# Half the lags of an autocorrelation on TensorE, with the mirror image written by ScalarE

**Profiler page.** One profiled execution on the slowest core, in us unless ns is written; L12 is line 12 of the kernel. 1 busy time (PEld: TensorE's weight loads), 2 busy tenths in 40 slices (PEclk: granted clock), 3 DMA queues, 4 the chain that ended last, 5 costly groups with the idle time before them and its releaser, 6 DMA issues.

```text
span 2010.4 us, 32848 instructions
## 1 busy us (share of the span) xinstructions
PE 1959.8 (97%) x10906; PEld 1577.3 (78%) x10906; DVE 1595.9 (79%) x2979; ACT 1479.7 (74%) x2970; POOL 1230.8 (61%) x853
## 2 busy tenths in 40 slices
PE   7998999999999999999999999999999999999998
PEld 6574666677888888888888888888888888888877
DVE  7767899857778778788778787878787878787888
ACT  5244866557777878787878787878787878787776
POOL 5643777644656566666656666565666565656666
PEclk9999999999999999999999999999999999999999
DMA  5614322444434233433333333333333333433423
GB/s 206 187 51 144 108 85 94 149 154 126 131 102 132 93 132 96 129 112 127 118 118 119 105 119 105 119 120 111 125 115 112 116 109 115 155 117 108 135 96 122
DMA packets 114473, 242.01 MB, mean 120 GB/s; under 512 B 23681, under 2 KB 24705, under 8 KB 113794
## 3 DMA queue, kind: packets, MB, share of 16 engines
q1 hardware_dynamic: 110466, 227.32, 35.3%
q0 software_dynamic: 3840, 12.59, 2.2%
HBM read 227.01 MB, written 12.85 MB: 119 GB/s over the span
## 4 chain that ended last, share of the span: by engine, by line
PE 77%; DVE 1%; issue 0%; ACT 0%; DVEq 0%; ACTq 0%
PE s_ps L73 13%; PE s_ps L75 13%; PE s_ps L74 13%; PE s_ps L1845 6%; PE s_ps_o L73 6%; PE s_ps_o L75 6%; PE s_ps_o L74 6%; PE s_ps L1811 5%; PE s_ps L1853 4%; PE s_ps L1803 3%; PE s_ps L1829 1%; PE s_ps L1789 1%; DVE s_cv L2084 0%; PE s_ps L1795 0%; DVE s_state L2060 0%
## 5 line engine op out<-in xcount | busy, mean ns | idle before, releaser
L2262 POOL TENSOR_TENSOR w_lo<-w_raw,w_hi 128x1024 fp32r<-128x1024 f32 x142 | 339.8, 2398 | 534.9 <-ACT w_hi L1916 534.9
L73 PE MATMUL s_ps<-h_hi,w_hi 128*128 128x512 f32 x1152 | 462.9, 402 | 5.9 <-DVE s_hid L2089 4.3
L75 PE MATMUL s_ps<-h_hi,w_lo 128*128 128x512 f32 x1152 | 450.2, 391 | 0.0
L74 PE MATMUL s_ps<-h_lo,w_hi 128*128 128x512 f32 x1152 | 448.5, 389 | 0.0
L2084 DVE SCALAR_TENSOR_TENSOR s_cv<-s_ps,s_par,s_cv 128x511 f32<-128x511 f32 (+2 forms) x480 | 355.7, 744 | 14.8 <-ACT s_cv L1959 9.0
L2279 POOL TENSOR_TENSOR s_lm<-s_lm,s_cbt 128x512 f32<-128x512 f32 x256 | 326.0, 1295 | 12.5 <-ACT s_lm L1941 12.5
L1934 ACT ACTIVATE s_lm<-s_rows,s_steps 128x128 f32<-128x128 f32 x1024 | 312.4, 391 | 2.0 <-PE s_ps L1845 2.0
L1959 ACT ACTIVATE s_cv<-s_ps,s_par 128x512 f32<-128x512 f32 x160 | 124.4, 778 | 221.9 <-PE s_ps L75 221.9
L73 PEld LDWEIGHTS s_ps<-h_hi,w_hi 128*128 128x128 f32 x1152 | 216.5, 188 | 52.2 <-DVE s_hid L2089 5.3
L75 PEld LDWEIGHTS s_ps<-h_hi,w_lo 128*128 128x128 f32 x1152 | 216.2, 188 | 47.5
L74 PEld LDWEIGHTS s_ps<-h_lo,w_hi 128*128 128x128 f32 x1152 | 216.9, 188 | 41.1
(11 more groups left out here) (289 smaller groups left out, 4113.5 us busy)
## 6 DMA issues: line engine op xcount, KB each, us to landing
w_raw<-in_w_in SPq DMA_DIRECT2D x144, 512.0 KB, 3.6
s_rows<-acs_dram SPq DMA_DIRECT2D x256, 256.0 KB, 4.4
s_wo_raw<-in_w_out SPq DMA_DIRECT2D x128, 256.0 KB, 3.4
w_raw<-in_gu_q SPq DMA_DIRECT2D x14, 512.0 KB, 3.6
f_d_q<-in_d_q SPq DMA_DIRECT2D x28, 256.0 KB, 2.7
f_d_w<-in_d_s SPq DMA_DIRECT2D x28, 256.0 KB, 3.5
table<-shifted SPq DMA_DIRECT2D x16, 256.0 KB, 2.6
xs<-in_x SPq DMA_DIRECT2D x8, 256.0 KB, 6.1
```

The lines of the kernel that those rows point to most:

```text
L73: nc.tensor.matmul(dst, l_hi, r_hi, start=start, stop=False)
L74: nc.tensor.matmul(dst, l_hi, r_lo, start=False, stop=False)
L75: return nc.tensor.matmul(dst, l_lo, r_hi, start=False, stop=stop)
L2262: nc.gpsimd.tensor_tensor(w_lo[:, slot, :], w_raw[:, slot, :], w_hi[:, slot, :].bitcast(F32), ALU.subtract).then_inc(w_lo_ready, 1)
```

**Starting point.**

| | before |
|---|---|
| timed runs | 2016.41, 2019.86, 2019.89 us; median 2019.86 us |
| span of the profiled execution, first to last instruction | 2010.4 us |
| mean granted TensorE clock | 0.997 |
| busy: TensorE / VectorE / ScalarE / GpSimd | 97% / 79% / 74% / 61% |
| layer 0 | 0 to 194 us of the span |
| correlations of the first half on TensorE | 57.6 to 66.8 us |
| correlations of the second half on TensorE | 137.2 to 146.1 us |

**Task.**

```python
x = L0_attn_x                                   # (2, 512, 512)
xn = _layernorm(x, axis=-1)
# _L0_attn_ref(xn):
f = jnp.fft.rfft(xh, axis=-1)
corr = jnp.fft.irfft(f * jnp.conj(f), n=L, axis=-1)      # L = 512 lags
weights, delay = jax.lax.top_k(corr, 6)
tmp_corr = jax.nn.softmax(weights, axis=-1)
idx = (init_index + delay[..., None]) % L
s = jnp.sum(jnp.take_along_axis(xh, idx, axis=-1) * tmp_corr[..., None], axis=-2)
g = _silu(_L0_ffn_ref(xn, ...))                 # relu(up)^2, down; latent, expert, top-2 routing; layernorm
x = x + s * g
# layer 1: x = x + mixer(layernorm(x)) * silu(quantised_ffn(layernorm(x)))
```

**Patch.** The inverse transform's tables are cut from 512 to 258 columns (`LAGS`), so that each of the eight matmuls of a tile writes 258 columns, lags 0 to 257. ScalarE then writes lags 0 to 256 to a new SBUF tile `corr`, and lags 255 down to 1 once more, in reverse, as lags 257 to 511. VectorE's two maximum instructions read `corr` instead of PSUM. `corr` has two buffers; ScalarE waits for VectorE's index work of two tiles before. All four tiles' copies stand ahead of the four exponentials in ScalarE's program. In layer 1, a semaphore of GpSimd's `memset` is dropped, and VectorE waits instead for the semaphore of the cast that follows it on GpSimd.

```diff
--- before.py
+++ after.py
@@ -26,6 +26,7 @@
 LAT = 256
 KL = LAT // P
 NE = 8
+LAGS = D // 2 + 2
 
 HEADS = 128
 HP = 64
@@ -90,8 +91,9 @@
         upw_hi, upw_lo = sb("upw_hi", [P, KD, UP], F32R), sb("upw_lo", [P, KD, UP], F32R)
         fc1w_hi, fc1w_lo = sb("fc1w_hi", [P, KD, LAT], F32R), sb("fc1w_lo", [P, KD, LAT], F32R)
         gatew_hi, gatew_lo = sb("gatew_hi", [P, KD, NE], F32R), sb("gatew_lo", [P, KD, NE], F32R)
-        idft_hi, idft_lo = sb("idft_hi", [P, 2, D], F32R), sb("idft_lo", [P, 2, D], F32R)
-        nyq = sb("nyq", [1, D], F32R)
+        idft_hi, idft_lo = sb("idft_hi", [P, 2, LAGS], F32R), sb("idft_lo", [P, 2, LAGS], F32R)
+        nyq = sb("nyq", [1, LAGS], F32R)
+        corr = sb("corr", [P, 2, D])
         downw = sb("downw", [P, KU, D])
         moe = sb("moe", [P, KL, D])
         gamma = sb("gamma", [P, D])
@@ -114,11 +116,11 @@
         pair = raw[:, KD * UP + KD * D // 2:].rearrange("p (j n) -> p j n", j=2)
         flat = mixed[:].rearrange("p a d -> p (a d)")
         fc1w = flat[:, 0:KD * LAT].rearrange("p (k n) -> p k n", k=KD)
-        idft = flat[:, KD * LAT:].rearrange("p (k n) -> p k n", k=2)
+        idft = flat[:, KD * LAT:KD * LAT + 2 * LAGS].rearrange("p (k n) -> p k n", k=2)
         fc2w = flat[:, 0:KL * D].rearrange("p (k n) -> p k n", k=KL)
         expT = raw[:, KD * UP:KD * UP + KL * LAT].rearrange("p (k n) -> p k n", k=KL)
         gatew = raw[:, KD * UP + KD * D // 2 + D + 2 * NE:][:, 0:KD * NE].rearrange("p (k n) -> p k n", k=KD)
-        nyq_raw = routed[0:1, 0, :]
+        nyq_raw = routed[0:1, 0, 0:LAGS]
         logT = routed[0:NE, 1, :]
         stats = sb("stats", [P, 2, 6])
         mv = sb("mv", [P, NT, 2])
@@ -165,6 +167,7 @@
         pe_d = sem("pe_d")
         dve_took = sem("dve_took")
         squared = sem("squared")
+        corr_ready = sem("corr_ready")
         topk_ready = sem("topk_ready")
         gathered = [sem(f"gathered{i}") for i in range(2)]
         mixed_ready = sem("mixed_ready")
@@ -327,10 +330,10 @@
                     turn(dve_took, i)
                     c = slice(t * P, (t + 1) * P)
                     for j in range(2):
-                        three_passes(nc, ps_d[:, i % 4, :], pw_hi[:, j, c], pw_lo[:, j, c],
+                        three_passes(nc, ps_d[:, i % 4, 0:LAGS], pw_hi[:, j, c], pw_lo[:, j, c],
                                      idft_hi[:, j, :], idft_lo[:, j, :], j == 0, False)
-                    nc.tensor.matmul(ps_d[:, i % 4, :], pn_hi[:, c], nyq[:], start=False, stop=False)
-                    nc.tensor.matmul(ps_d[:, i % 4, :], pn_lo[:, c], nyq[:], start=False,
+                    nc.tensor.matmul(ps_d[:, i % 4, 0:LAGS], pn_hi[:, c], nyq[:], start=False, stop=False)
+                    nc.tensor.matmul(ps_d[:, i % 4, 0:LAGS], pn_lo[:, c], nyq[:], start=False,
                                      stop=True).then_inc(pe_d, 1)
 
                 pe.wait_ge(squared, (n + 1) * KU)
@@ -413,6 +416,19 @@
             def act_scores(n):
                 act.wait_ge(pe_d, d_log(n) + 1)
                 nc.scalar.activation(logT, ps_d[0:NE, d_log(n) % 4, :], ACT.Copy).then_inc(route_ready, 1)
+
+            def act_corr(n):
+
+                half = D // 2
+                for t in range(TB):
+                    i, g = d_corr(n, t), n * TB + t
+                    act.wait_ge(pe_d, i + 1)
+                    if g >= 2:
+
+                        act.wait_ge(topk_ready, g - 1)
+                    nc.scalar.activation(corr[:, g % 2, 0:half + 1], ps_d[:, i % 4, 0:half + 1], ACT.Copy)
+                    nc.scalar.activation(corr[:, g % 2, half + 1:], ps_d[:, i % 4, half - 1:0:-1],
+                                         ACT.Copy).then_inc(corr_ready, 1)
 
             def act_latent(n):
                 for m in range(KL):
@@ -478,6 +494,7 @@
                     for m in range(KL):
                         act.wait_ge(pe_a, a_moe(m) + 1)
                         nc.scalar.activation(moe[:, m, :], ps_a[:, a_moe(m) % 4, :], ACT.Copy).then_inc(act_took, 1)
+                act_corr(n)
                 for t in range(TB):
                     g = n * TB + t
 
@@ -681,9 +698,9 @@
                     tokens(n)
                 for t in range(TB):
                     g, i = n * TB + t, d_corr(n, t)
-                    dve.wait_ge(pe_d, i + 1)
-                    link(nc.vector.max(top[:, g, :], ps_d[:, i % 4, :]))
-                    nc.vector.max_index(delay[:, g % 2, :], top[:, g, :], ps_d[:, i % 4, :]).then_inc(dve_took, 1)
+                    dve.wait_ge(corr_ready, g + 1)
+                    link(nc.vector.max(top[:, g, :], corr[:, g % 2, :]))
+                    nc.vector.max_index(delay[:, g % 2, :], top[:, g, :], corr[:, g % 2, :]).then_inc(dve_took, 1)
                     dve.wait_ge(dve_took, i + 1)
 
                     link(nc.vector.tensor_tensor(rowbase[:, g, :], delay[:, g % 2, :], rowbase[:, g, :], ALU.add))
@@ -858,7 +875,6 @@
         hw_ready = sem("m_hw_ready")
         h_hi_ready = sem("m_h_hi_ready")
         h_lo_ready = sem("m_h_lo_ready")
-        ones_ready = sem("m_ones_ready")
         wdt_split = sem("m_wdt_split")
         dt_proj = sem("m_dt_proj")
         v_ready = sem("m_v_ready")
@@ -1070,7 +1086,7 @@
             dve.wait_ge(dt_ready, n + 1)
             dve.wait_ge(aexp_ready, 1)
             link(dve.tensor_scalar(step, dt[:, c], aexp[:, 0:1], -1.0, ALU.mult, ALU.mult))
-            dve.wait_ge(ones_ready, 1)
+            dve.wait_ge(gu_f_ready, 1)
             for t in range(TB):
                 at = slice((n * TB + t) * P, (n * TB + t + 1) * P)
                 dve.tensor_tensor_scan(acs[:, at], ones[:], step[:, t * P:(t + 1) * P], 0.0, ALU.mult,
@@ -1415,7 +1431,7 @@
                 nc.gpsimd.tensor_tensor(d_lo[:, i % 2, :], d_w[:, i % 3, :], d_hi[:, i % 2, :].bitcast(F32),
                                         ALU.subtract).then_inc(d_lo_ready, 1)
 
-            nc.gpsimd.memset(ones[:], 1.0).then_inc(ones_ready, 1)
+            nc.gpsimd.memset(ones[:], 1.0)
             whole_gate_up(0)
             pool.wait_ge(wdt_split, 1)
             nc.gpsimd.tensor_tensor(wdt_lo[:], wdt[:], wdt_hi[:].bitcast(F32), ALU.subtract).then_inc(wdt_split, 1)
@@ -2378,10 +2394,10 @@
     sin_even[:, 0] = np.cos(np.pi * half)
     dft = np.stack([np.concatenate([wave(np.cos, half, even), sin_even], 1),
                     np.concatenate([wave(np.cos, half, odd), wave(np.sin, half, odd)], 1)])
-    tau = np.minimum(t, D - t)
-    idft = np.stack([wave(np.cos, tau, f).T for f in (even, odd)]) * (2.0 / D)
+    lag = np.arange(LAGS)
+    idft = np.stack([wave(np.cos, lag, f).T for f in (even, odd)]) * (2.0 / D)
     idft[0, 0] = 1.0 / D
-    nyq = np.where(t % 2, -2.0 / D, 0.0)[None]
+    nyq = np.where(lag % 2, -2.0 / D, 0.0)[None]
 
     def lay(m):
         return np.ascontiguousarray(m.reshape(-1, P, m.shape[-1]).transpose(1, 0, 2)).astype(np.float32)
```

**Predicted.** TensorE was taken to bound layer 0; 1.5 us from the first half and 3.3 us from the second gave 4.8 us off 2019.9, so 2015.2 us was predicted, range 2011.5 to 2019.3.

**Effect.** New time over old: 0.9974, so close to no change.

| | before | after |
|---|---|---|
| timed, median (8 runs each) | 2017.57 us (2015.42 to 2020.56) | 2010.94 us (2008.14 to 2015.52) |
| ratio of the two, 95% interval | | 0.9974 (0.9962 to 0.9986) |
| span of the profiled execution | 2010.4 us | 2007.1 us |
| time of the same execution | not recorded | 2008.87 us |
| TensorE busy | 1959.8 us | 1952.2 us |

By the ratio the kernel became faster by 0.26%, 5.2 us of 2017.6 (0.14 to 0.38%, that is 2.8 to 7.7 us). The forecast was 4.8 us. Its absolute time of 2015.2 us rested on a median of 2019.9 us for the kernel before; in the comparison that kernel measured 2017.6 us.

A forecast was written before the change was run, and what follows sets the result against it.

The forecast's parts named there:

- What a matmul of 258 columns costs: Layer 0's correlations: about half of 0.23 us per matmul, 0.10 us less, saving 0.83 us a tile and 3.3 us a half.
- The changes to and from the one-row matmuls: In layer 0's correlation tiles on TensorE: their extra cost stays with 258 columns; no size given.
- The first half keeps only 1.5 us: At the fourth dft group TensorE comes forward about 1.5 us; the other 1.8 us become a wait for routed tile 3's bank.
- The copies leave the gathers where they are: Second half's first maxima: tile ready 0.83 us sooner, ScalarE's two copies take about 0.8 us, so the gathers keep their place.
- The end of layer 0 hangs on TensorE: VectorE waits 2.58 and 1.01 us for TensorE there; the second half keeps 3.3 us if VectorE's end moves too.
- Layer 1 takes it over: After layer 0: layer 1 takes over the saving of 4.8 us unchanged.

**Why the prediction was right in its sum and wrong about the end of layer 0.**

The change made the kernel 0.26% faster (0.14 to 0.38%), 5.2 us; 4.8 us were forecast. The main cause is TensorE's saved columns. With 258 instead of 512 correlation columns in the second half, and the copies in both kernels, the kernel was 0.37% faster. With 258 columns in both halves and no copies it was 0.38% faster than before (0.25 to 0.51%), though there VectorE's two maximum instructions were shorter as well (0.43 us each instead of 0.69). The copies alone made it 0.12% slower (0.04 to 0.21%). With the indirect DMAs replaced by plain ones the change shortened layer 0 by 6.99 us, which is both halves' columns.

**What a matmul of 258 columns costs: right, slightly too small.** The forecast took half of 0.23 us and then reckoned with 0.10 us saved a matmul, 0.83 us a tile and 3.3 us a half; half of 0.23 would be 0.115 us, or 0.92 us a tile. The trace after has matmuls 0.12 us apart and tiles 1.36 us apart instead of 2.22, 0.86 us less. From the first correlation matmul to the first shared one it is 5.71 us instead of 9.20 in the first half and 5.30 instead of 8.79 in the second, 3.5 us each. The changes to and from the one-row matmuls kept their extra cost of about 0.1 us, as was said. The Trainium skill, TensorE: Matmul & The Clock Gate, section Back-to-back issue gap, gives N / 2.4 + 2.5 ns as the gap of an isolated matmul at the higher clock (2.4 GHz; the granted clock was 1.0 in both stretches); that would be 110 ns for 258 columns and 216 ns for 512, an estimate by that page, and the trace's 0.12 and 0.23 us stand a little above both. For a stream of weight loads and matmuls the same section of the Trainium skill has about 131 ns as measured at 512 columns; this stream took 0.23 us, and the measurement decides.

**The first half keeps only 1.5 us: the mechanism right.** The forecast said that VectorE's mixing there runs behind the gathers and doesn't move, so that the fourth routed tile leaves its bank no sooner and TensorE, which needs the bank, waits. VectorE's fourth mix began 45.40 us after the first correlation matmul, before it 45.50, and TensorE waited 2.3 us for the bank. With 258 columns in the first half only, 1.60 us of the 3.5 us reached the second half. In the profiled execution after, it was 0.44 us: ScalarE read the third routed tile 10.6 us late, which put its read of the fourth 0.94 us later against the first correlation matmul. With plain DMAs instead of the indirect ones VectorE's fourth mix began 3.7 us sooner (41.66 instead of 45.40 us), the wait was gone and the first half kept its 3.50 us. Those DMAs took away the late reads as well; but in the first profile before, which had none, ScalarE's read of the fourth tile came at 45.47 us, and with 258 columns in the first half only at 45.27 us, with the third tile read 8.9 us late. So the gathers' pace holds the first half's columns back, and late reads can add to it.

**The copies leave the gathers where they are: nearly right together with the saved columns, but the copies aren't free.** The first maxima of the second half come 2.03 us after its first matmul instead of 2.21: TensorE's 0.86 us less and some 0.7 us of copying nearly cancel out. Where the columns stayed at 512, the same copies put the maxima 0.7 us later and cost 0.12%, 2.4 us. Why 0.7 us become 2.4 is not settled; the interval reaches down to 0.8 us.

**The end of layer 0 hangs on TensorE: this step failed.** The forecast named two waits of VectorE for TensorE in the profile before, 2.58 and 1.01 us (a third of 2.61 us stands between them), and let the end of layer 0 follow TensorE by the full sum. In the profile after, TensorE began its last mix 3.3 us sooner, counted from the first correlation matmul, but layer 1 began only 1.9 us sooner. In between stood a late read: the second routed tile of the second half was computed at 158.9 us and read by ScalarE at 167.72 us, VectorE waited 3.69 us for it, and VectorE's own chain from there to layer 1 takes 23.7 us and no longer waited for TensorE. The same distance, 23.7 us (24.2 in one), stands in all six profiles in which the tile was read 7.8 us late or more. The lateness isn't the change's doing. The unchanged kernel, profiled again, had that tile read 5.6 us late, which TensorE's mix still covered; with only the layer 1 part of the change, so with layer 0's program as before, it was 11.3 us and layer 0 took 140.9 us instead of 136.4. Seven of the eight profiles with indirect DMAs had the tile read 5.6 to 12.7 us late; the one that the forecast was read from was the exception. The two profiles with plain DMAs had no such delay.

**Why the sum came out all the same: partly chance, and not fully explained.** One term, the end following TensorE, was not what happened in the profiled execution, and another, the first half's 1.5 us, was 0.44 us there. The profiled pair shows 1.9 us for layer 0, and the whole spans differ by 3.3 us (0.7 us of it before the first correlation matmul); but the profile before was of an execution without the delay, about 5 us shorter than the kernel's median. In single profiles the delay costs more where the second half has 512 columns. Beyond what TensorE's mix needs it cost 4.3 us with the layer 1 part alone, 4.3 us with the copies alone and 3.0 us with 258 columns in the first half only, against 1.0 to 1.5 us in the three kernels with 258 columns in the second half; in both profiles of the kernel before it cost nothing. That would let the change gain more than its columns in a usual execution, as the 0.37% for the second half's columns do (some 7.4 us, for 3.5 us of columns). But the timed runs with plain DMAs don't confirm it. They took 0.13% (2.6 us) off the kernel with 512 columns and, by its ratio beside the whole change's (0.9944 and 0.9974, in different sessions), 0.30% (6 us) off the changed one. Of these 6 us some 2 to 3 are the first half's columns that it then keeps (3.50 us instead of 0.44 to 1.60), which leaves 3 to 4 us for the delay, no less than in the kernel before, with intervals of 2 us and more either way. So whether the change shortens the delays is open; one profile of each kernel can't tell.

**Layer 1 takes it over: right.** From its start to the end the ten profiles need 1813.6 to 1817.5 us, in no order that follows the change, and the layer 1 part of the change alone measured 0.9996 (0.9986 to 1.0007). The longest of the ten is that of the layer 1 part alone. There the late read had TensorE idle for 9.5 us between the layers, and its granted clock then stood at the lower of its two levels (0.5) for 10.2 and once more for 3.4 us; in the kernel before it was 6.8 us, after 5.4 us idle.

**What to carry to other kernels.**

A saved column is worth its time only as far as the next wait: find, in the stretch behind it, the first bank or buffer that an engine with its own pace must free, and count from there; here one half kept 3.5 us and the other 0.4 to 1.6 us. A single profile may be the lucky one: where the end of a stage hangs on a few semaphores, profile the unchanged kernel twice before reading a critical path from it, and set the profiled execution's time beside the timed runs; here it was some 3 us below the shortest of the eight. If a consumer starts microseconds after its producer's last instruction and idles meanwhile, lay the same two instructions of a second profile of the same program beside them before looking for a missing dependence: here the distance was 0.04 us in one and 5.56 us in the other.

**What the runs showed of the hardware.**

While GpSimd's indirect DMAs ran, ScalarE began to read a routed tile up to 12.7 us after TensorE's last matmul for it had ended, while TensorE itself mostly went on at its pace. Seven of the eight profiles with indirect DMAs had the second half's second tile read 5.6 to 12.7 us late, all but the first profile of the kernel before. Neither of the two with plain DMAs of the same size had it (0.03 and 0.04 us), and the timed runs of the 512-column kernel spread over 3.4 us (11 runs) instead of 8.9 us (17 runs). Whether the semaphore's update or ScalarE's reaction to it was late is not shown, since the trace's update records have gaps. What in the indirect DMAs does it is not shown either: these runs changed the issuing engine, the kind of DMA and its addresses together, and moved the stores of the finished rows.

ScalarE copied 255 columns out of PSUM in reverse order in 0.38 us, and 257 in forward order in 0.39 us.
